# The first attention of a two-block kernel: 16 periods of two units, 32-row scores, tiled masks, a new order of loads

### What is the reference?

```python
# block 0, sublayer 1: 16 heads of width 8; keys and values are the raw context
q = layernorm(x).reshape(8, 128, 16, 8);  k = v = ctx.reshape(8, 128, 16, 8)
energy = einsum('nqhd,nkhd->nhqk', q, k);  energy = where(mask == 0, -1e22, energy)
attn = softmax(energy / sqrt(128), -1)
x = x + tanh(g_xattn[0]) * (einsum('nhqk,nkhd->nqhd', attn, v).reshape(8, 128, 128) @ w_out.T + b_out)
# block 0, sublayer 2: FFN whose weights are mixed per batch by a gate (mean over tokens of relu(x @ gate_w1.T + b) @ gate_w2.T)
# block 1, sublayer 1: single-head causal attention with Wq, Wk, Wv;  sublayer 2: top-1 of 16 experts plus a shared expert
```

### What does the change do?

The 32 steps become 16 periods p of two units each. A score product reads only the 32 rows of the queries and keys that hold its four heads; the keys of a batch shrink from 128x2048 to 128x512 numbers. From period 2 on, each unit's mask is added by four 32x32 products; the odd unit of a pair uses a copy of the mask shifted by 32 rows, made by DMA. The transposed probabilities of a pair lie in two adjacent PSUM banks and leave in one copy of 1024 columns. The values of two units accumulate into one 128-column slice, so that two instead of four transposes return the heads. The inverse deviations of the first two normalisations are made on GpSimd (add, then power -0.5) instead of ScalarE (Ln, Exp). The context and x load in parts of 1, 3 and 4 batches, and VectorE makes batch 0's keys straight from PSUM. The expert and mixing weights and the fill of the sorted rows load in pieces, three in flight. Two groups of weight transposes move from behind the gate into the last periods. Small products keep TensorE occupied while it waits for the first loads.

```diff
-        END = UNITS + 9
+        PAIRS = UNITS // 2
+        END = PAIRS + 5
...
+        PARTS = [(0, 1), (1, 4), (4, 8)]
+        HEADS_AT, BACK_AT, OUT_AT, GATE_AT = 3, 4, 5, 6
+        def score_bank(u):
+            return 6 if u == 3 else u % 3 if u < 3 else (u - 1) % 3
...
             for e in range(E0):
-                load(tw1[RO * e:RO * e + RO, :, :], a["L0_ffn_TW1"][e].rearrange("(q r) h -> r q h", r=RO), "tw1_loaded")
+                load_in_turn(tw1[RO * e:RO * e + RO, :, :], a["L0_ffn_TW1"][e].rearrange("(q r) h -> r q h", r=RO))
...
-            load(gate_up[:], a["L1_ffn_gate_up_proj"].rearrange("e h f -> h e f"), "experts_loaded")
+            for e in range(0, E1, 2):
+                load_in_turn(gate_up[:, e:e + 2, :], a["L1_ffn_gate_up_proj"][e:e + 2].rearrange("e h f -> h e f"))
...
             def make_keys(b):
-                n = HG if b == 0 else HEADS
-                for h in range(0, HEADS, n):
-                    pool.tensor_tensor(keys[b % 2][:, h:h + n, :], cT[:, b:b + 1, :].to_broadcast([P, n, P]),
-                                       head_of[:, h:h + n].unsqueeze(2).to_broadcast([P, n, P]), ALU.mult
...
+                pool.tensor_tensor(keys[b % 2], cT[:, b:b + 1, :].to_broadcast([P, HG, P]),
+                                   quad_of[:, :].unsqueeze(2).to_broadcast([P, HG, P]), ALU.mult
...
+            def make_rstd(b):
+                pool.wait_ge(sem["var_ready"], b + 4)
+                step(pool.tensor_tensor(var_ln[:, b:b + 1], mv[:, 1, b, 1:2], eps[:], ALU.add))
+                pool.tensor_tensor(rstd[:, 1, b:b + 1], var_ln[:, b:b + 1], minus_half[:], ALU.pow
...
# VectorE, in each period
+                    for u in (2 * p, 2 * p + 1):
+                        v.wait_ge(sem["scores"], u + 1)
+                        v.tensor_reduce(neg_max[:, u, :], in_bank(score_bank(u)), X, ALU.max, negate=True).then_inc(sem["max_made"], 1)
...
-                    v.tensor_copy(probsT[u % 2][:], in_bank(3 + u % 2)).then_inc(sem["probs_T_out"], 1)
+                    v.wait_ge(sem["probs_T"], 2 * q + 2)
...
+                    v.tensor_copy(probsT[q % 2].rearrange("p h t -> p (h t)"), pair_T[:]).then_inc(sem["probs_T_out"], 1)
...
# TensorE
-                    mm(bank[s % 3][:], xnT[:, b, :], keys[b % 2][:, HG * g:HG * g + HG, :], start=True, stop=False)
-                    mm(bank[s % 3][:], ident_b[:], mask_b[:, b:b + 1, :].to_broadcast([P, HG, P]), start=False,
-                       stop=True).then_inc(sem["scores"], 1)
...
+            def scores(p):
...
+                for u in (2 * p, 2 * p + 1):
+                    if u >= 4:
+                        pe.wait_ge(sem["probs_made"], u - 2 if u > 6 else u - 3)
+                    if p < 2:
+                        mm(bank[score_bank(u)][:], ident_b[:], mask_b[:, b:b + 1, :].to_broadcast([P, HG, P]), start=True, stop=False)
+                        continue
+                    turn, mask = ((0, mask_b), (1, mask_next))[u % 2]
+                    for j in range(4):
+                        to = slice(32 * j, 32 * j + 32)
+                        at = slice(32 * ((j + turn) % 4), 32 * ((j + turn) % 4) + 32)
+                        mm(bank[score_bank(u)][to, :], ident_b[at, at], mask[at, b:b + 1, :].to_broadcast([32, HG, P]),
+                           start=True, stop=False)
+                pe.wait_ge(sem["keys_made"], b + 1)
+                for u in (2 * p, 2 * p + 1):
+                    rows = slice(32 * (u % UB), 32 * (u % UB) + 32)
+                    mm(bank[score_bank(u)][:], xnT[rows, b, :], keys[b % 2][rows, :, :], start=False, stop=True
+                       ).then_inc(sem["scores"], 1)
...
+            def probs_transposed(q):
...
+                    pe.wait_ge(sem["probs_T_out"], q)
+                for u in (2 * q, 2 * q + 1):
+                    pe.wait_ge(sem["probs_made"], u + 1)
+                    for h in range(HG):
+                        n = transpose(bank[3 + u % 2][:, col(h)], probs[u % 4][:, h, :])
...
+            def values(q):
...
+                for j in range(2):
+                    for h in range(HG):
+                        n = mm(bank[5][32 * h:32 * h + 32, col(k)], vals_window(b % 2, 2 * k + j, h),
+                               probsT[q % 2][:, HG * j + h, :], start=(j == 0), stop=(j == 1))
```

More of the change, by code:

```diff
@@ L39, in flamingo_gated_blocks @@
     HG = 4
+    HB = HD + 1
+    VAL_STEP = P + HB
     UB = HEADS // HG
@@ L46, in flamingo_gated_blocks @@
     LOADED = 4 * MAX_INNER + 5
+    FILLS = (LOADED + 3) // 4
+    TURNS = 3
+    EXPERTS_IN = 2 * E0 + E1 // 2 + E1 // 4
     ROW = D + 1
@@ L53, in sb, with ps @@
             return ctx.enter_context(nc.sbuf_tensor(name, shape, dt))
-        bank = [ctx.enter_context(nc.psum_tensor(f"bank{i}", [P, 512], F32)) for i in range(8)]
+        def ps(name, n=1):
+            return ctx.enter_context(nc.psum_tensor(name, [P, 512 * n], F32))
+        score_banks = [ps(f"bank{i}") for i in range(3)]
+        pair_T = ps("pair_T", 2)
+        bank = score_banks + [pair_T[:, 0:512], pair_T[:, 512:1024]] + [ps(f"bank{i}") for i in range(5, 8)]
         sorted_rows = nc.dram_tensor("sorted_rows", (LOADED * P, RECORD), F32, kind="Internal").ap()
@@ L238, in groups_at, with chain_row, wait_in_turn @@
             return [(n, *g[1:]) for n, g in enumerate(GROUPS) if g[0] == s and engine in (None, g[4])]
-        def chain_row(step, offset):
-            b, r = divmod(step - offset, UB)
+        def chain_row(p, offset):
+            b, r = divmod(p - offset, 2)
             return b if r == 0 and 0 <= b < B else None
+        HEADS_AT, BACK_AT, OUT_AT, GATE_AT = 3, 4, 5, 6
+        def score_bank(u):
+            return 6 if u == 3 else u % 3 if u < 3 else (u - 1) % 3
         STEPS = END
+        def wait_in_turn(engine, n):
+            for turn in range(TURNS):
+                engine.wait_ge(sem[f"in_turn{turn}"], 16 * ((n - turn + TURNS - 1) // TURNS))
         @block.sync
@@ L251, in load, with load_x, load_mask @@
                 sp.dma_start(dst, src, **kw).then_inc(sem[s], 16)
-            for h in range(2):
+            def load_x(i):
+                rows = slice(*PARTS[i])
+                load(x[:, rows, :], a["x"][rows].rearrange("b s d -> s b d"), f"x_loaded{i}")
+            def load_mask(h):
                 rows = slice(4 * h, 4 * h + 4)
-                load(x[:, rows, :], a["x"][rows].rearrange("b s d -> s b d"), f"x_loaded{h}")
-                if h == 0:
-                    load(c[:, 4:8, :], a["ctx_1024"][4:8].rearrange("b s d -> s b d"), "c_loaded1")
                 load(mask_i[:, rows, :], a["mask_Bx1xSxS2_ik1"][rows].rearrange("b o s k -> s (b o) k"),
                      f"mask_loaded{h}")
+            load_x(0)
+            load_mask(0)
+            load_x(1)
+            load_x(2)
+            load_mask(1)
             for slot, name in ((WO, "L0_xattn_w_out"), (GW1, "L0_ffn_gate_w1"), (WK, "L1_xattn_Wk_w"),
@@ L352, in _ @@
             make_vals(0)
+            first_rstd(1)
+            pool.wait_ge(sem["heads_made"], 1)
             make_keys(1)
+            pool.wait_ge(sem["c_loaded1"], 16)
             make_vals(1)
+            pool.wait_ge(sem["mask_loaded1"], 16)
+            pool.wait_ge(sem["mask_made"], 1)
+            pool.tensor_scalar(mask_b[:, 4:8, :], mask_i[:, 4:8, :], 0.0, MASKED_L0, ALU.is_equal, ALU.mult
+                               ).then_inc(sem["mask_made"], 1)
             make_keys(2)
+            first_rstd(2)
@@ L398, in _ @@
                 make_keys(b)
+                make_rstd(b - 3)
                 make_vals(b)
+            for b in range(B - 3, B):
+                make_rstd(b)
             pool.wait_ge(*pre_emptied("v", 1))
@@ L474, in empty_groups, with exps @@
                     i.then_inc(sem["pre_out_s"], 1)
-            def first_inv_std(h):
-                act.wait_ge(sem["var_ready"], h + 1)
-                inv_std(0, slice(4 * h, 4 * h + 4), "rstd_ready")
             act.wait_ge(sem["eps_made"], 1)
-            first_inv_std(0)
             empty_groups(-1)
-            for s in range(STEPS):
-                b = chain_row(s, 2 * UB)
+            act.wait_ge(sem["mask_made"], 1)
+            act.dma_start(mask_next[32:P, 0:4, :], mask_b[0:P - 32, 0:4, :]).then_inc(sem["mask_turned0"], 16)
+            act.dma_start(mask_next[0:32, 0:4, :], mask_b[P - 32:P, 0:4, :]).then_inc(sem["mask_turned0"], 16)
+            def exps(u):
+                act.wait_ge(sem["max_made"], u + 1)
+                if u >= 4:
+                    act.wait_ge(sem["probs_T"], u - 3)
+                for h in range(HG):
+                    i = A(probs[u % 4][:, h, :], bank[score_bank(u)][:, h * P:(h + 1) * P], ACT.Exp, bias=neg_max[:, u, h:h + 1])
+                i.then_inc(sem["probs_made"], 1)
+            for p in range(STEPS):
+                b = chain_row(p, OUT_AT)
                 if b is not None:
                     act.wait_ge(sem["o_T"], b + 1)
```

(172 more changed lines are left out.)

183 lines of the change are left out of this document (111 added, 72 removed).

### What did one profiled run look like?

One profiled execution on the slowest core, in us unless ns is written; L12 is line 12 of the kernel. 1 busy time (PEld: TensorE's weight loads), 2 busy tenths in 40 slices (PEclk: granted clock), 3 DMA queues, 4 the chain that ended last, 5 costly groups with the idle time before them and its releaser, 6 DMA issues.

```text
span 211.1 us, 4066 instructions
## 1 busy us (share of the span) xinstructions
PE 184.2 (87%) x1300; PEld 132.0 (63%) x1301; DVE 123.4 (58%) x349; ACT 114.3 (54%) x381; POOL 70.5 (33%) x76
## 2 busy tenths in 40 slices
PE   0388999999999999879999999999888959599980
PEld 0334555655555555547999977887545518599880
DVE  2439778677676768636673325688487304245650
ACT  2516666776767667564306674569491206356740
POOL 3098984936153300000600000000005710346564
PEclk9999999999999999999999999999999999879996
DMA  4969999999999999100000000000001239910000
GB/s 100 305 157 176 111 112 112 126 124 130 272 387 336 301 259 247 43 2 0 3 0 0 3 0 0 0 5 0 0 2 53 100 100 271 293 36 27 21 22 10
DMA packets 26166, 22.40 MB, mean 106 GB/s; under 512 B 2514, under 2 KB 21369, under 8 KB 26147
## 3 DMA queue, kind: packets, MB, share of 16 engines
q1 hardware_dynamic: 24402, 20.32, 47.8%
q0 software_dynamic: 928, 1.58, 2.3%
q10 hardware_dynamic: 816, 0.26, 0.5%
HBM read 17.29 MB, written 5.46 MB: 108 GB/s over the span
## 4 chain that ended last, share of the span: by engine, by line
PE 70%; DMA 8%; DVE 7%; issue 6%; POOL 3%; ACT 3%; POOLq 1%; SPq 1%; ACTq 0%; DVEq 0%
PE bank L1012 15%; PE bank L951 13%; PE bank L1091 7%; PE bank L1052 5%; PE bank L1244 5%; DMA early<-sorted_rows 4%; PE bank L1126 4%; PE bank L1013 3%; DMA c<-in_ctx 3%; PE bank L1253 3%; PE bank L1103 3%; POOL sorted_rows L414 2%; PE bank L1063 2%; PE bank L1059 2%; PE bank L1127 2%
## 5 line engine op out<-in xcount | busy, mean ns | idle before, releaser
L498 ACT ACTIVATE probs<-bank,neg_max 128x128 f32<-128x128 f32 x128 | 36.5, 369 | 19.5 <-DVE neg_max L721 16.4
L1012 PE MATMUL bank<-keys,xnT 128*128 128x512 f32 x64 | 36.2, 649 | 0.8 <-DVE xnT L697 0.8
L721 DVE TENSOR_REDUCE neg_max<-bank 128x4 f32<-128x512 f32 x32 | 22.1, 690 | 19.8 <-PE bank L1013 19.7
L345 POOL TENSOR_TENSOR keys<-cT,head_of 128x2048 f32<-128x2048 f32 (+1 forms) x11 | 29.3, 2673 | 11.4 <-ACT cT L470 7.3
L414 POOL DMA_INDIRECT sorted_rows<-x_rows,slot_i x8 | 7.9, 993 | 58.3 <-DVE x_rows L850 56.5
L427 POOL DMA_INDIRECT out_x<-tw,token_of x17 | 16.7, 983 | 21.9 <-DVE tw L911 12.2
L727 DVE COPY probsT<-bank 128x512 f32<-128x512 f32 x32 | 21.8, 680 | 0.9 <-PE bank L951 0.9
L951 PEld LDWEIGHTS bank<-ident,probs 128*128 128x128 f32 x128 | 15.6, 141 | 8.2 <-ACT probs L498 4.3
L1244 PE MATMUL bank<-tw 128*128 128x128 f32 x136 | 19.3, 288 | 0.2 <-ACT tw L597 0.2
L951 PE MATMUL bank<-ident,probs 128*128 128x128 f32 x128 | 19.2, 273 | 0.0
L1244 PEld LDWEIGHTS bank<-tw 128*128 128x128 f32 x136 | 17.7, 203 | 0.5 <-ACT tw L597 0.4
(11 more groups left out here) (172 smaller groups left out, 338.1 us busy)
## 6 DMA issues: line engine op xcount, KB each, us to landing
tw<-in_L_ffn_TW SPq DMA_DIRECT2D x16, 256.0 KB, 14.8
gate_up<-in_L_ffn_gate_up_proj SPq DMA_DIRECT2D x1, 4096.0 KB, 33.4
sorted_rows<-empty_row SPq DMA_DIRECT2D x1, 3212.5 KB, 28.6
early<-sorted_rows SPq DMA_DIRECT2D x1, 1290.0 KB, 8.0
keys<-sorted_rows SPq DMA_DIRECT2D x1, 1216.0 KB, 11.6
x<-in_x SPq DMA_DIRECT2D x2, 256.0 KB, 5.5
early<-in_mask_Bx1xSxS_ik SPq DMA_DIRECT2D x2, 256.0 KB, 6.7
early<-in_L_ffn_W SPq DMA_DIRECT2D x2, 256.0 KB
```

The lines of the kernel that those rows point to most:

```text
L345: pool.tensor_tensor(keys[b % 2][:, h:h + n, :], cT[:, b:b + 1, :].to_broadcast([P, n, P]), head_of[:, h:h + n].unsqueeze(2).to_broadcast( ...
L498: i = A(probs[s % 3][:, h, :], bank[s % 3][:, h * P:(h + 1) * P], ACT.Exp, bias=neg_max[:, s, h:h + 1])
L721: v.tensor_reduce(neg_max[:, s, :], in_bank(s % 3), X, ALU.max, negate=True).then_inc(sem["max_made"], 1)
L1012: mm(bank[s % 3][:], xnT[:, b, :], keys[b % 2][:, HG * g:HG * g + HG, :], start=True, stop=False)
```

### How long did it take before?

| | before |
|---|---|
| time, median of 3 | 217.93 us (212.84 to 218.17) |
| time of the profiled execution | 212.84 us |
| span of the profiled execution | 211.1 us |
| TensorE busy | 184.2 us (87%) |
| VectorE busy | 123.4 us (58%) |
| ScalarE busy | 114.3 us (54%) |
| GpSimd busy | 70.5 us (33%) |
| mean granted TensorE clock | 0.983 |

### Did it help?

Run time went down by 7.4%.

| | before | after |
|---|---|---|
| time, median of 12 | 212.9 us (210.71 to 218.42) | 196.49 us (195.42 to 197.49) |
| time of the profiled execution | 212.84 us | 196.89 us |
| span of the profiled execution | 211.1 us | 195.0 us |
| TensorE busy | 184.2 us | 172.3 us |
| VectorE busy | 123.4 us | 120.2 us |

The ratio is 0.9265, 95% interval 0.9231 to 0.9299: the kernel became 7.3% faster. Some executions of the kernel before and of the experiments came over 1.5%, and up to 7%, longer than the shortest of the same kernel; they are in the medians and ranges of the table, but not in the ratios and comparisons.

A forecast was written before the change was run, and what follows sets the result against it. TensorE was taken to bound the first attention, VectorE close behind. Savings of 10 us (pairs), 3 (start) and 1 to 1.5 (last periods), together 14 off 212.8, gave 199, stated as 200 us, range 193 to 210.

The forecast's parts named there:

- TensorE sets the pace, and the change takes its work away: First attention: TensorE's chain of waits sets the pace; its work falls from 4.62 to about 3.7 us for two units.
- the chain of a batch: First attention: a batch's chain adds 0.6 us to TensorE's work, within its about 3.7 us for a pair.
- 4.0 us for a pair: First attention: TensorE 3.7, VectorE 3.6 us, few transpose and score banks cost something; 64 us for 16 pairs, saving 10.
- The start: Before the first scores: with batch 0 loaded first they begin near 9 us instead of 12.13, saving 3 us.
- The last periods save 1 to 1.5 us: End of the first attention: two groups moved into the last periods save 1 to 1.5 us.
- The loads arrive in time: Loads issued in turns should still arrive in time; no size given.
- The strongest way to the other side: First attention: no 32-row overlap, VectorE's copy delays maxima, GpSimd powers late; pair 4.9 us, kernel about 218; slower: chance 0.04.

### Why was the prediction right?

The forecast was 200 us, 193 to 210, and faster by over 2% with a chance of 0.87; it was 196.5 us. The time lies in the range, but two terms were wrong in opposite directions.

**Main cause.** The kernel became faster because two score products that read different 32-row strips run at the same time on TensorE, which sets the pace of the first attention. The four records of a pair take 1.06 us instead of 1.91. With both products put on the same strip, and nothing else changed, they took 1.91 us again, the stretch of the scores went from 53.7 to 64.1 us, and the kernel took 206.4 to 206.9 us instead of 196.5: 10 of the about 16 us. So the overlap is 10.4 of the 19.6 us that this stretch gained. Another 3.2 us are lost when the small products that keep TensorE busy at the start are left out. The remaining 6 us agree with what a batch of the version without the overlap gained on the kernel before, 8.6 against 9.4 us: its values and projections are shorter. That part is read from the traces and no run isolates it.

The Trainium skill, page "TensorE: Matmul & The Clock Gate", section "Part 3: Packing small matmuls — row/col tiling", states that small products in different row strips of the array run concurrently; the trace agrees, with 1.06 against 1.91 us. The same page, in "Why this matters for your kernels", says that a product with K=32 takes as long alone as one with K=128, and that the gain is the concurrency. That agrees as well: with the 32-row product alone put into the old kernel, it took 1.05 us once TensorE had reached full speed, where the old one took 0.86 to 1.06.

**TensorE sets the pace, and the change takes its work away: right.** It was busy for 72.35 of 73.3 us in this stretch before and for 52.11 of 53.7 us after. The terms were close: 1.2 us forecast for a pair's scores and 1.06 measured, masks 0.3 and 0.34 to 0.42, transposes 0.9 and 0.87, values 0.7 and 0.57, the chain of a batch 0.6 and 0.65, TensorE in all 3.7 and 3.53.

**4.0 us for a pair: mis-sized.** The forecast added 0.3 us to TensorE's 3.7 because VectorE, the one pair of transpose banks and the three score banks would cost something. They cost nothing in the steady part: a pair takes 3.53 us there, and the chain of waits runs through TensorE alone. VectorE was estimated at 3.6 us for a pair; it was busy for 47.95 us in 16 pairs, 3.0 us each. The base was also too long: 16 whole pairs were counted, 64 us, but from the first score product to the end of the last one there are 15 periods and one group of products, which at 3.53 us makes 54.1 us (15 × 3.53 + 1.1), and 53.7 us were measured. The stretch gained 19.6 us where 10 were forecast.

**The start: right.** The first scores were expected near 9 us instead of 12.1, and began at 8.4. Part of the gain behind the start is speed, not order, and the forecast had no term for it: with the ten small products, which occupy TensorE from 1.8 us on, the first pair of score products takes 1.11 us. Without them the first three pairs took 2.01 us each, and the kernel 199.5 us, 3 us more.

**The last periods save 1 to 1.5 us: wrong, by about 7 us.** The stretch from the last score product to the first mixing product became 5.9 us longer, 21.8 instead of 15.9. With the two moved groups put back behind the gate it was 21.7 us, and the kernel 196.3 us, so the move is worth nothing, and it is not what lengthens the stretch either. The traces point to the depth of the pipeline. The projection of batch 6 begins 3.0 us after the last scores end in the kernel before (88.4 against 85.4 us), and 7.6 us after it in the new one (69.7 against 62.1). For batch 7 it is 9.1 and 13.6 us, so 4.5 of the 5.9 us lie ahead of the last projection. The projection of batch 6 in the kernel before (start us, us, what):

```profile
88.36 0.43 PE bank L1059 x2
```

A batch's projection now stands four periods, eight units, behind its last scores, where it stood five steps behind. So the chains of the last two batches both run with little beside them. The later one of them in the kernel after, from batch 7's projection to its normalised rows, is this (start us, us, what; hand-overs of under 0.1 us are left out):

```profile
75.76 0.50 PE bank L1194 x2
76.29 0.30 DVE x L840
76.61 0.30 DVE stats L745
76.94 0.19 DVE mv L746
77.20 0.20 POOL var_ln L416
77.47 0.56 POOL rstd L417
78.06 0.03 DVE xn L749
```

TensorE is busy for 15.95 of 21.8 us in the whole stretch. The powers on GpSimd add little: from the variance (L746) to the normalised rows (L749) 0.93 us pass here, and 0.70 us passed with ScalarE's Ln and Exp in the kernel before. No run changed the depth, so this cause is argued from the two traces and not isolated.

**Not in the sum: the clock behind the attention.** The granted clock is 0.50 from 83.9 to 87.7 us and 0.67 to 90.3 us, which is the level of 1.2 GHz for the first of these windows and for part of the second; before the change it was 1.00 in that part of the kernel. The first 32 mixing products take 3.71 and 2.67 us where later groups of 16 take 1.79 us: 2.8 us lost. Ahead of the fall TensorE had been idle for 27% of the stretch from the last score product and had then run very small products (8x8). No run changed this, so what brought the clock down is open. The whole rest is only 1.3 us longer.

**The loads arrive in time: right.** No engine waited for the mixing or expert weights. With the large loads whole, the busy time of TensorE in the stretch of the scores stayed (52.30 us), but its idle time rose from 1.6 to 5.4 us, and two executions took 196.3 and 198.9 us. That the pieces help by a little is possible and not settled.

**The strongest way to the other side** had three parts: no overlap of the 32-row products, a long copy that holds up the maxima, and late GpSimd powers; together they were to make 4.9 us for a pair. Even with the overlap taken away a pair took 4.29 us. VectorE's maxima then waited for TensorE (5.4 us in all between 15 and 70 us) and not for the copy.

In the total, the stretch of the scores gained 9.6 us more than forecast, and the last periods and the rest gave back about 8 us of that. That the total came out so close is luck in good part: two errors of this size happened to cancel.

### What carries over to other kernels?

In these runs, products with few contraction rows paid only in company: issue two that read different 32-row strips next to each other, and check in the profile that the busy time of the group falls while the mean of a record stays. Alone, such a product was no shorter, and put alone into the old loop it made that kernel 8% slower in its shortest execution. Where a loop is made coarser, count how many units its dependent chain lags behind at the end, since the drain can give back part of what the steady state gains (5.9 of 19.6 us here, with the lag as the likely cause).

### What did the runs show of the hardware?

TensorE can stay at half speed while it is busy all the time. In the traced execution (236.7 us, the longest of four) of the old kernel with only the 32-row product put in, it ran without a gap from 20 us on, and its score products still took 2.00 us until 61 us and 1.05 us from 64 us on. The granted clock in the records did not show it. Windows of that kernel, with the score products alone (window, length, TensorE's busy us, its weight loads, granted clock, DMA share, GB/s):

```profile
50.00:60.00 10.00, 4.14 (x4) 1.00 (x4) 1.00 1.05 262
80.00:90.00 10.00, 4.33 (x9) 1.17 (x8) 1.00 0.37 101
```

In the first window TensorE is busy for about 1 us per record, in the second for half of that, and both show a granted clock of 1.00. So the speed of TensorE is to be read from the duration of one known product as well. The Trainium skill, page "TensorE: Matmul & The Clock Gate", section "Seeing it yourself", warns that the clock events in a trace on this chip have been seen to be unreliable, and the clock to be stuck at a quarter of its pulses for over 50 us. This trace agrees that the records can miss a slow clock; the slow stretch lasted 49 us here, and by the durations it was half speed, not a quarter. What kept the speed low is open, and one trace can't say whether the 32-row products had a part in it: the same products in pairs, without the small products at the start, reached full speed by 21 us.
